# Two transformer half-layers in one kernel: the second half of x moved behind the fourth up weight in the load queue

## The edit

The issue that loads the second half of x (256 rows of 512 bytes, 128 KB) is moved in SP's order from ahead of units 2 and 3 to behind unit 3, ahead of unit 4. Nothing else differs.

```diff
             sp.dma_start(up_whole[:, 1:3], t["w_up"][:, 1:3]).then_inc(s_up[1], 16)
-            sp.dma_start(x_all[:, tiles(1), :], x_dram[:, tiles(1), :]).then_inc(s_x[1], 16)
             for u in range(2, NU):
                 chunks = slice(UNITS[u][0], UNITS[u][-1] + 1)
                 sp.dma_start(up_whole[:, chunks], t["w_up"][:, chunks]).then_inc(s_up[u], 16)
+                if u == 3:
+                    sp.dma_start(x_all[:, tiles(1), :], x_dram[:, tiles(1), :]).then_inc(s_x[1], 16)
             sp.dma_start(packs["selectors"][:], t["selectors"]).then_inc(s_sel, 16)
```

## What the kernel has to compute

```python
def ffn(x):                                   # 16 experts, 2 for each token, and a shared one
    scores = softmax(x @ Wg.T); wk, idx = top_k(scores, 2)
    cw = sum(one_hot(idx, 16) * wk[..., None], axis=1)
    h = gated(einsum('td,edh->teh', x, W1))   # gated: u, g = split(y, 2); u * silu(g)
    z = einsum('te,teh,ehd->td', cw, h, W2)
    return z + gated(x @ Ws1) @ Ws2

x = x + 0.5 * ffn(layernorm(x))
x = x + attention(layernorm(x))               # 16 heads of 8, causal, rotary positions
x = x + 0.5 * ffn(layernorm(x))
```

## The kernel as it stood

| what | value |
|---|---|
| time, median of 3 runs | 111.08 us (110.56 to 111.15) |
| profiled execution: its time / span of its slowest core (core 5) | 110.08 us / 108.4 us |
| spans of cores 0 to 7 | 107.6, 108.0, 107.3, 108.1, 107.4, 108.4, 107.8, 107.7 us |
| busy share PE / DVE / ACT / POOL | 93% / 71% / 60% / 43% |
| granted TensorE clock, all cores | 1.00 |
| core 5, issue of the second half of x (L746): start, time to landing | 2.72 us, 5.3 us |
| core 5, issue of units 2, 3, 4 (L749): first start, times to landing (least, middle, most) | 3.19 us; 5.5, 7.1, 7.3 us |
| core 5, bytes moved from 4 to 6 us and from 10 to 12 us | 231 and 310 GB/s |

### Its profile

The page is one execution under the profiler, slowest core; times in us unless marked ns, Lnnn a source line. Parts: engine busy times, 40 slices in busy tenths (PEclk is TensorE's granted clock), DMA queues, the critical chain, the costliest instruction groups (busy, mean ns, idle before and its releaser), DMA issues.

```text
span 108.4 us, 3303 instructions; the slowest of 8 cores (107.3 to 108.4 us)
## 1 busy us (share of the span) xinstructions
PE 100.3 (93%) x1293; PEld 86.0 (79%) x1293; DVE 76.6 (71%) x206; ACT 65.0 (60%) x125; POOL 46.8 (43%) x92
## 2 busy tenths in 40 slices
PE   5988697999999899999999999999989999999991
PEld 5878577999999777767777767865669989999990
DVE  1478199753757779999999989984075568947452
ACT  5053993684491271688775685899948399950200
POOL 6652774388299122346326124147226174440000
PEclk9999999999999999999999999999999999999999
DMA  2899997100000000000000000000000000000101
GB/s 60 159 182 285 344 242 150 48 6 0 0 0 6 0 6 0 6 0 0 6 0 6 0 0 6 0 6 0 0 9 0 0 0 0 6 0 0 48 0 48
DMA packets 2558, 4.42 MB, mean 41 GB/s; under 512 B 368, under 2 KB 1520, under 8 KB 2416
## 3 DMA queue, kind: packets, MB, share of 16 engines
q1 hardware_dynamic: 2400, 4.16, 15.7%
q10 hardware_dynamic: 144, 0.07, 0.2%
HBM read 3.96 MB, written 0.26 MB: 39 GB/s over the span
## 4 chain that ended last, share of the span: by engine, by line
PE 66%; ACT 8%; DVE 8%; DMA 7%; issue 4%; SPq 2%; POOL 2%; DVEq 0%; ACTq 0%; POOLq 0%
PE ps L353 17%; PE ps L381 12%; PE ps L455 7%; DMA probs_b<-in_w_up 7%; PE ps L505 5%; PE ps L486 4%; PE ps L392 4%; ACT probs_b L1017 3%; PE ps L344 3%; PE ps L463 3%; PE ps L515 2%; PE ps L470 2%; PE ps L548 2%; DVE kept L264 2%; PE ps L432 1%
## 5 line engine op out<-in xcount | busy, mean ns | idle before, releaser
L353 PE MATMUL ps<-xf_parts,up_parts 128*128 128x256 f32 x216 | 32.8, 293 | 1.8 <-ACT act L992 1.1
L353 PEld LDWEIGHTS ps<-xf_parts,up_parts 128*128 128x128 f32 x216 | 27.6, 189 | 2.8 <-ACT act L992 1.3
L381 PE MATMUL ps<-c_downs,hid 128*128 128x128 f32 x144 | 18.9, 276 | 0.0
L381 PEld LDWEIGHTS ps<-c_downs,hid 128*128 128x128 f32 x144 | 17.6, 191 | 0.2
L1332 DVE TENSOR_REDUCE neg_max<-ps 128x2 f32<-128x768 f32 (+1 forms) x16 | 16.4, 1082 | 0.5 <-PE ps L463 0.2
L803 POOL TENSOR_TENSOR hid<-product,spread 128x512 f32<-128x512 f32 x10 | 12.7, 1282 | 8.8 <-ACT spread L984 7.1
L1017 ACT ACTIVATE probs_b<-ps 128x1024 f32<-128x1024 f32 (+1 forms) x16 | 14.3, 948 | 3.0 <-PE ps L486 3.0
L992 ACT ACTIVATE act<-ps 128x512 f32<-128x512 f32 (+1 forms) x20 | 10.7, 561 | 5.6 <-PE ps L353 4.6
L1256 DVE TENSOR_TENSOR product<-ps,act 128x512 f32<-128x512 f32 x16 | 10.9, 685 | 3.2 <-PE ps L353 3.0
L455 PE MATMUL ps<-stacked 32*128 32x256 f32 (+1 forms) x96 | 11.3, 311 | 0.0
L455 PEld LDWEIGHTS ps<-stacked 32*128 32x128 f32 x96 | 7.3, 183 | 3.1 <-issue 1.6
(11 more groups left out here) (118 smaller groups left out, 174.1 us busy)
## 6 DMA issues: line engine op xcount, KB each, us to landing
c_rows<-in_rows SPq DMA_DIRECT2D x1, 1026.0 KB, 15.6
probs_b<-in_w_up SPq DMA_DIRECT2D x4, 256.0 KB, 6.3
c_downs<-in_downs SPq DMA_DIRECT2D x1, 576.0 KB, 10.4
c_late<-in_late SPq DMA_DIRECT2D x1, 512.0 KB, 12.8
c_selectors<-in_selectors SPq DMA_DIRECT2D x1, 320.0 KB, 7.8
x_all<-in_x SPq DMA_DIRECT2D x2, 128.0 KB, 3.7
probs_b<-in_w_up SPq DMA_DIRECT2D x1, 128.0 KB, 4.1
out<-x_all SPq DMA_DIRECT2D x1, 128.0 KB, 1.9
```

The lines of the kernel that those rows point to most:

```text
L353: last = mm(bank[:, i * HALF:(i + 1) * HALF], up_parts[a][:, ch, side, :], xf_parts[n][:, b, :], start=(e == 0), stop=(e == len(UP_TERMS) ...
L381: last = mm(out_of(n, i), hid[:, k % HID_SLOTS, j * HALF + i * P:j * HALF + (i + 1) * P], c["w_down"][:, UNITS[u][j], :], start=first, sto ...
```

## A guess before measuring

The prediction took loads to bound the start and TensorE the rest; unit 3 landing 0.4 to 0.8 us sooner in the slowest core gave 0.6 us less, 110.4 us, 8 times in 10 between 109.7 and 111.2 us.

## On the chip

Faster: a run takes 0.91% less time than it did.

| | before | changed |
|---|---|---|
| time, median of 9 runs each | 111.08 us (110.36 to 111.45) | 109.75 us (109.45 to 110.47) |
| ratio (95% interval) | | 0.9909 (0.9882 to 0.9937) |
| profiled execution: time / span of its slowest core | 110.08 us / 108.4 us (core 5) | 109.74 us / 108.0 us (core 0) |
| spans of cores 0 to 7 | see above | 108.0, 107.4, 107.2, 107.5, 107.3, 107.1, 107.9, 107.4 us |

The forecast was 0.6 us less; 109.75 us is inside its range by 0.05 us. Lines of the changed kernel stand one or two numbers later than before (L953 is now L954, L1187 is L1188).

The account below looks back on a forecast made before the run.

Parts of the forecast that it names:

- Main cause: Start of the kernel: ScalarE's first gate waits for unit 3; moving x lands unit 3 0.4 to 0.8 us sooner.
- The delay reaches the end: After the loads TensorE bounds the kernel, its work following without larger gaps, so a delay at the front reaches the end.
- The gain of the slowest core: Slowest core can use all of unit 3's 0.4 to 0.8 us, cores like core 2 about 0.2 us; 0.6 us less expected.
- The issue time as a part of the gain: On SP, ahead of unit 3: the change takes one issue of 0.43 us out of the way, besides the 128 KB.
- The room for x: Before the normalisation of x's second half: x may land up to 0.9 us after unit 3 at no cost.
- the feared way to lose: x straggles more than 1.5 us behind unit 3; normalisation and unit 4's low part slip; kernel takes about 111.7 us.
- Unit 4: In SP's load order, unit 4 has the same bytes ahead of it as before the change.

## Looking back

### Why the prediction was right, and where its size was off

**Main cause, forecast and shown.** ScalarE must split unit 3 of the up weights before it applies the first gate, so a late unit 3 delays the first products, GpSimd's root and the normalisation of the second half of x; in two traces of the kernel before, that normalisation starts 2.12 to 2.27 us behind the table load that ScalarE does between this split and the gate, in all 16 cores. With the 128 KB of x behind unit 3, that unit landed at 9.60 and 9.28 us (mean of the cores, two traces) in place of 9.95 and 10.08 us, and in the latest core at 10.1 and 9.5 us in place of 10.8 us. The time fell to 0.9909 of before, and in a second session to 0.9905. With x put behind unit 2 but still ahead of unit 3 the kernel took 0.9983 of before (0.9965 to 1.0), so most of the gain needs x behind unit 3. With a copy of x left in the old place and x behind unit 3 it took 1.0035, but there x itself came last in six of the eight cores, so this run does not separate the two. These kernels and the changed one were run in different sessions, each beside new runs of the kernel before.

**The delay reaches the end: held.** The prediction had TensorE's work follow the front without larger gaps. From the point where TensorE turns the routing weights to the end of the span it is 90.7 us before and after, and over eight traces the time lies 96.5 to 96.8 us behind the latest start of that normalisation.

**The gain of the slowest core: mis-sized.** The prediction took 128 KB at 231 GB/s (0.55 us), beside the issue of 0.43 us, as a unit 3 that lands 0.4 to 0.8 us sooner, and booked 0.6 us for the slowest core. The mean over the cores does fit: (9.95 + 10.08 - 9.60 - 9.28) / 2 = 0.58 us for unit 3, and 0.56 us less in the mean span (107.88 to 107.32 us). But the time is that of the latest of eight cores, and the latest gained more: the slowest span fell from 108.75 to 107.73 us, by 1.02 us. The spread between the cores shrank too, from 108.75 - 107.88 = 0.87 us above the mean to 107.73 - 107.32 = 0.41 us. So the term should have been about 1.0 us. That the time still fell inside the forecast range, by 0.05 us, is luck. Why the latest core gains more than the average one was not isolated; that the fastest gain hardly anything (107.15 to 107.03 us) fits the fastest core in the first trace of before, where ScalarE waited only 0.23 us for unit 3.

**The issue time as a part of the gain: not borne out.** With x issued early by ScalarE, SP issued unit 3 0.47 us sooner and still the kernel took 1.0003 of before (0.9976 to 1.0031); unit 3 landed at 9.75 us in the mean and at 10.7 us in the latest core. By this run the bytes have to go; the earlier issue alone brings nothing that can be measured in the time. The Trainium skill says in "DMA: Bandwidth & Descriptors", section "Issuing engines are not separate DMA queues", that transfers started by different engines run on the same 16 DMA engines and interleave, and that issuing from several engines saves only the sequencer's time; this run agrees.

**The room for x: too large.** The prediction gave x 0.9 us behind unit 3 at no cost (2.8 us from unit 3's landing to the normalisation less 1.9 us from x's). In core 0 of the changed kernel x lands at 11.00 us and the normalisation starts at 13.11 us: x needs 2.1 us, and the room is 0.7 us; 0.13 us of the difference is the way from landing to the first statistics, which the 1.9 us left out. x came 0.7 us behind unit 3 in the mean (10.29 against 9.60 us), just within it, but 1.2 us in core 0, which therefore became the slowest core. It cost the time little: in the cores where unit 3 comes last the normalisation starts 2.26 us behind the gate's table load, so core 0 would have started near 10.46 + 2.26 = 12.7 us (an estimate), and core 6, at 13.07 us, would have been the latest. One place further back, behind unit 4, x landed at 11.39 us in the mean and the kernel took 1.0087 of before. So the feared way to lose is real; of the places tried, this one is the last that avoids it in most cores. But not all of that loss is x's lateness: in five of the eight executions a core's mean granted clock was 0.984, and these took 111.29 to 111.68 us; the three others took 110.50 to 110.66 us beside 110.19 us before.

**Unit 4: nearly as forecast.** Unit 4 has the same bytes ahead of it as before. Its landing moved from 11.18 and 11.25 us to 11.45 and 11.34 us in the mean. In core 5 of the changed kernel ScalarE did wait 0.56 us for it, at no cost: that core has the earliest turn of the routing weights (16.35 us) and the shortest span (107.1 us).

### What to carry to other kernels

When every core loads its weights at the start, rank the loads by the engine that waits longest for each, in that engine's program order, and compare the cores: here the start of one split explained nearly all of the spread of the spans (in the kernel before, the span ends 97.0 to 97.2 us behind the start of the table load that follows this split, in all eight cores). A load that has slack may go behind the one that is waited for, but only as far as its own chain allows (0.7 us here), measured from landing to the point where the two chains meet. Size the gain on the latest core, not on the mean: 0.56 us for the mean was 1.0 us for the time.

### What the runs showed of the hardware that was not expected

- What is issued behind a transfer may delay it too; the traces suggest this and do not show it. With unit 2 directly behind it, unit 1 landed at 7.29, 6.85, 6.89 and 6.60 us (means of the cores in four traces: x behind unit 3 twice, behind unit 2, behind unit 4); with 128 KB of x there, at 6.72, 6.46 and 6.61 us, with the same bytes ahead of it. The means overlap, but the timelines list a wait of ScalarE for unit 1 in ten of the 32 cores of the first group, up to 0.71 us, and in none of the 24 of the second. The Trainium skill says in "DMA: Bandwidth & Descriptors", section "Two DMAs through the same engine are not ordered", that descriptors of one queue of one DMA engine start in order but are pipelined, and that nothing orders transfers across the 16 engines; no run here separates either from the spread between traces.
- TensorE's granted clock can fall in a single core for a few microseconds near the start. With x behind unit 4 it was 0.50 (1.2 GHz) in core 7 from 16 to 18 us, after the engine had been busy 0.36 and 0.16 us in the two microseconds from 13 to 15 us. Core 0 of the same execution, busy 0.10 and 0.41 us in them, kept 1.00, so what decides is not shown. A mean clock of 0.984 or 0.985 in some core occurred in five of eight executions of that kernel, in four of ten with the copy, in three of ten with x issued by ScalarE (110.56 to 110.84 us, where six others took 109.97 to 110.23 us) and in one of nine of the changed kernel (110.47 us, its slowest), and in none of 40 of the kernel before (29 and 11 in two sessions).
- ScalarE's sequencer issued a transfer at 0.93 us while its table load ran from 0.79 to 2.07 us, although the activation that stands ahead of it in the program ran only at 2.08 us.
- The gate's table load took 1.28 us and the gate followed at once (11.44 + 1.28 = 12.72, gate at 12.74 us, core 5 before).
